# Local attention on one Trainium2 core: the bias of the exponentials computed on GpSimd instead of VectorE

## The edit

The product of maximum and norm leaves VectorE's tile function. It becomes a function `exp_bias` on GpSimd, called after the scaling of tile t-1's keys and before the addition for tile t. The wait for the Newton step's last product is dropped, since GpSimd made that product itself a step earlier.

```diff
@@ -1152,10 +1152,6 @@
                     sv = banks[:, 5:7, 0:256].rearrange("p e (c k) -> p e c k", c=4)
                     dve.tensor_reduce(fm[:, p, :, :].rearrange("p c e -> p e c"), sv, AX.X, ALU.max,
                                       negate=True).then_inc(A["m"], 1)
-                    need(A["nw"], 4 * j + 4, 4)
-                    need(A["m"], j + 1)
-                    dve.tensor_tensor(fb[:, p, :, :], fm[:, p, :, :], rn[:, p, 0:8].rearrange("p (c e) -> p c e", e=2),
-                                      ALU.mult).then_inc(A["bi"], 1)
                 if valid(t - 3, pairs):
...
+            def exp_bias(need, j, slot):
+                need(A["m"], j + 1)
+                pool.tensor_tensor(fb[:, slot, :, :], fm[:, slot, :, :],
+                                   rn[:, slot, 0:8].rearrange("p (c e) -> p c e", e=2), ALU.mult).then_inc(A["bi"], 1)
 
             def att_tile(need, t, s4):
                 p, q = s4 % 2, 1 - s4 % 2
@@ -1383,6 +1384,8 @@
                     x = qr[q][:, 1, :, :]
                     pool.tensor_tensor(x, x, rn[:, q, 8:16, None].to_broadcast([P, FH, DH]),
                                        ALU.mult).then_inc(A["sc"], 1)
+                if valid(t - 2, pairs):
+                    exp_bias(need, t - 2, p)
                 if valid(t, pairs):
                     need(A["f"], t - 1)
```

## The computation

```python
q = l2norm(q) * qs                      # norm over the 64 columns of a head
k = l2norm(k) * ksc
q, k = rotary_xpos(q, k)                # q * cos * scale + rotate_half(q) * sin * scale, ...
...
sim = jnp.einsum('bhwid,bhwjd->bhwij', 8.0 * bq, bk)
sim = jnp.where(mask, -jnp.finfo(sim.dtype).max, sim)
attn = jax.nn.softmax(sim, axis=-1)     # 8 heads, windows of 64
out = jnp.einsum('bhwij,bhwjd->bhwid', attn, bv)
x = x + o @ wo
```

## Where the time went without the edit

| what | value |
|---|---|
| time, median of 3 (lowest to highest) | 1167.89 us (1166.99 to 1172.68) |
| profiled execution: own time, span | 1173.45 us, 1171.6 us |
| busy: PE, DVE, ACT, POOL | 1076.0, 894.8, 885.6, 675.4 us |
| chain that ended last, by engine | PE 45%, POOL 19%, ACT 13%, issue 12%, DVE 9% |
| first to last start of the bias product (L1157) | 539.6 to 1082.4 us |

### Its profile

One profiled execution on the slowest core, in us unless ns is written; L12 is line 12 of the kernel. 1 busy time (PEld: TensorE's weight loads), 2 busy tenths in 40 slices (PEclk: granted clock), 3 DMA queues, 4 the chain that ended last, 5 costly groups with the idle time before them and its releaser, 6 DMA issues.

```text
span 1171.6 us, 32692 instructions
## 1 busy us (share of the span) xinstructions
PE 1076.0 (92%) x10680; PEld 950.6 (81%) x10680; DVE 894.8 (76%) x2180; ACT 885.6 (76%) x2695; POOL 675.4 (58%) x920
## 2 busy tenths in 40 slices
PE   6899999999999999977999999679869999998697
PEld 6899999999999999966888888568658888886586
DVE  4677778877777777677888888539678888886496
ACT  3788888888888888846999999723359999997432
POOL 4655555555555555347777777511268777776134
PEclk9999999999999999998999999969989999999999
DMA  9400000000010000001111111010011111110001
GB/s 205 100 2 1 2 0 0 0 0 0 0 42 0 0 0 1 2 18 36 29 31 30 28 27 27 14 39 5 4 45 35 30 27 27 31 28 16 1 18 55
DMA packets 75057, 28.01 MB, mean 24 GB/s; under 512 B 56883, under 2 KB 72925, under 8 KB 74846
## 3 DMA queue, kind: packets, MB, share of 16 engines
q1 hardware_dynamic: 73244, 26.53, 9.7%
q10 hardware_dynamic: 1730, 0.43, 0.2%
HBM read 12.30 MB, written 2.10 MB: 12 GB/s over the span
## 4 chain that ended last, share of the span: by engine, by line
PE 45%; POOL 19%; ACT 13%; issue 12%; DVE 9%; ACTq 1%; POOLq 1%; DVEq 0%
PE bank L477 7%; PE bank L504 6%; PE bank L459 6%; PE bank L666 6%; PE bank L493 5%; POOL qr L1392 4%; POOL XC L1392 4%; ACT Pr L775 4%; POOL Pf L1369 4%; PE bank L468 3%; ACT Pf L868 3%; PE bank L681 2%; PE bank L560 2%; DVE mx L968 2%; POOL XC L1384 2%
## 5 line engine op out<-in xcount | busy, mean ns | idle before, releaser
L1348 POOL TENSOR_TENSOR Pr<-Pr,rc 128x512 f32<-128x512 f32 x128 | 133.2, 1040 | 147.5 <-DVE rc L972 147.5
L775 ACT ACTIVATE Pr<-bank,mx 128x128 f32<-128x128 f32 x512 | 180.5, 369 | 9.8 <-DVE mx L968 9.6
L868 ACT ACTIVATE Pf<-bank,fb,rn 128x64 f32<-128x64 f32 x512 | 158.0, 419 | 14.7 <-DVE fb L1157 14.7
L560 PE MATMUL bank<-Whl,hTh 128*128 128x512 f32 x384 | 135.4, 435 | 6.6 <-DVE hTl L1147 6.6
L477 PE MATMUL bank<-KT,QP 128*128 128x128 f32 x1024 | 135.1, 275 | 0.4 <-ACT Pr L775 0.4
L477 PEld LDWEIGHTS bank<-KT,QP 128*128 128x128 f32 x1024 | 125.6, 191 | 0.9 <-ACT Pr L775 0.6
L758 ACT ACTIVATE QP<-bank 128x512 f32<-128x512 f32 x128 | 76.6, 599 | 64.8 <-PE bank L459 64.6
L1020 DVE TENSOR_TENSOR PTl<-bank,PTh 128x512 fp32r<-128x512 f32 x128 | 88.5, 691 | 37.9 <-ACT PTh L763 37.5
L775 ACT ACTIVATION_READ_ACCUMULATOR Pr<-bank,mx 128x1 f32 x512 | 106.8, 209 | 0.0
L1392 POOL TENSOR_TENSOR XC<-XC 128x512 f32<-128x512 f32 x64 | 80.8, 1281 | 23.0 <-DVE XC L1116 23.0
L891 ACT ACTIVATE QP<-bank,b1g 128x512 f32<-128x512 f32 (+1 forms) x48 | 33.0, 687 | 79.3 <-PE bank L666 79.3
(11 more groups left out here) (177 smaller groups left out, 3500.0 us busy)
## 6 DMA issues: line engine op xcount, KB each, us to landing
VX<-V SPq DMA_DIRECT2D x128, 64.0 KB, 2.2
yc<-XC SPq DMA_DIRECT2D x64, 32.0 KB
yc<-XC SPq DMA_DIRECT2D x128, 15.8 KB
XC<-in_ctx SPq DMA_DIRECT2D x1, 1664.0 KB, 21.2
XC<-in_x SPq DMA_DIRECT2D x1, 1664.0 KB, 24.4
out<-XC SPq DMA_DIRECT2D x3, 512.0 KB, 3.2
QP<-in_L_xattn_Wkv SPq DMA_DIRECT2D x1, 1024.0 KB, 7.9
XC<-in_L_ffn_wqkv SPq DMA_DIRECT2D x2, 512.0 KB, 3.7
```

Source lines behind the costliest of these rows:

```text
L560: last = nc.tensor.matmul(bank[bk][:, :], l[:, slot, :], r[:, col:col + 512], start=(k == 0), stop=(k == 2))
L775: last = act.activation(Pr[:, u4, i, :], sv[:, i, :], ACT.Exp, bias=mx[:, u4, i:i + 1], accum_out=sm[:, u4, i:i + 1])
L868: last = act.activation(Pf[:, p, c, e, :], bank[5 + e][:, c * SEQ:(c + 1) * SEQ], ACT.Exp, bias=fb[:, p, c, e:e + 1], scale=rn[:, p, 2 * c ...
L1348: pool.tensor_tensor(Pr[:, b4, :, :], Pr[:, b4, :, :], rc[:, b4, :, None].to_broadcast([P, 4, KEYS]), ALU.mult).then_inc(s_pn, 1)
```

## Forecast, written ahead of the run

ScalarE was taken as the engine that hardly rests in local attention, waiting only for the bias. Removing up to 14.7 us of wait, less 2 to 3 us, gave about 12 us less: 1156 us, range 1148 to 1167.

## Measured

The edit saved 1.1% of the run time.

The changed kernel took 1158.14 us (median of 7, 1152.66 to 1160.49); the kernel before, over 7 runs, 1168.15 us (1165.71 to 1174.91). The ratio is 0.9887 with a 95% interval of 0.986 to 0.9914, so it is faster by 1.1%, about 13 us by that ratio; the two medians differ by 10.0 us. The profiled execution of the changed kernel took 1154.64 us, with a span of 1152.4 us.

What follows compares the result with a forecast made beforehand.

Steps and rivals of the forecast that it cites:

- VectorE is held up while GpSimd's addition runs: Local attention's tile loop: VectorE's product is stretched by GpSimd's addition in roughly every second tile, 1.25 us against a 174 ns median.
- ScalarE loses about 0.6 us in such a tile: In the tile shown, ScalarE, free near 650.0 after its copy, started the exponentials only at 650.61, waiting for the bias.
- The sum of up to 14.7 us, less 2 to 3: ScalarE's whole wait for the bias, 14.7 us, should vanish; 2 to 3 us taken off, about 12 us less.
- the deduction's reason: Why 2 to 3 us were taken off: the loop through GpSimd has little slack, and other waits take up part.
- GpSimd can bear the product: The product adds 0.2 to 0.3 us of GpSimd time per tile, which fits in its idle 1.2 us per tile.
- The way to a slower result: GpSimd waits for VectorE's maximum before adding; if that loop sets the period, about 13 us more, 1180 us; slower: chance 0.07.
- VectorE's freed time isn't on the path: VectorE gains 37.8 us of busy time from losing the product, mostly not on the path.

## Review

### Why the prediction was right, but for one of its reasons

The main cause of the measured gain is that VectorE's small product no longer runs into GpSimd's long addition, so that ScalarE, which has hardly any other idle time in the local attention, no longer waits for the bias: that wait fell from 14.7 to 2.7 us, and the two attention stages became 15.4 us shorter. The kernel went from 1168.15 to 1158.14 us (ratio 0.9887, 0.986 to 0.9914); 1156 us was forecast, with 1148 to 1167 as the range.

- **VectorE is held up while GpSimd's addition runs.** This was read from one row: a product with a median of 174 ns that took 1.25 us when it began 0.05 us after the addition. In the trace of the kernel before, 22 of the 64 products took over 1 us, all 22 in alternate tiles of the steady stretch, and each of them ended 0.02 to 0.03 us after the first half of an addition did (GpSimd adds in two instructions, one right behind the other). With the product left on VectorE and the addition made to wait for it, the median was 168 ns and the kernel took 1159.25 us, beside 1172.4 us for the kernel before in the same set of runs. With the product left on VectorE and only its maximum moved to PSUM, all products took 166 to 168 ns, also the 25 that began inside an addition, and the kernel took 1154.63 us, again beside 1172.4 us. Both show that it is the meeting of the two, and the second that this product is held only while both its inputs lie in SBUF.
- **A rule that bears on it.** By the Trainium skill, "SBUF — State Buffer", section "SBUF: two separate sides", a VectorE instruction with two SBUF inputs and a GpSimd instruction that reads SBUF compete for one port pair, which the first to start keeps for its whole instruction while the other is blocked. The traces agree: 1.25 us is what was left of the addition's first half (1.28 us), and with one input in PSUM the product took 0.17 us at the same place.
- **ScalarE loses about 0.6 us in such a tile.** Before, two steps, one with and one without a held product, took 6.69 + 7.18 = 13.87 us; now two take 13.2 us. The trace suggests why the held steps come in alternation: late exponentials delay the next inverse norms and so the next addition. In the tile after a held one the product began at 642.64, just ahead of the addition at 642.75, and was free; in the next it began at 649.33, behind the addition at 649.28, and was held.
- **The sum of up to 14.7 us, less 2 to 3.** The wait fell by 12.0 us, the 12 us that were forecast, but that the two agree is partly luck, since the deduction's reason missed. The loop from the inverse norms over GpSimd to the exponentials and back, and other waits, were to take part of the gain back; in the steady tiles they took nothing. The 2.7 us that stay are 4 waits, in the first two tiles of each layer, and all 22 waits of the steady tiles are gone. Nor was 14.7 us the most that could be won: the two stages became 15.4 us shorter. Exponentials that don't wait start 0.10 us before the copy's end, and a tile that waits loses that as well, which no wait row counts: 2.3 us over 22 tiles. About 1.1 us more goes with the clock: one step early in the first layer took 7.83 us before and 6.73 us now, and in the kernel before TensorE's granted clock was 0.51 there (547.0 to 550.5 us), close to the lower of its two levels, 1.2 and 2.4 GHz, against 1.00 in the changed one; the same step of the second layer took 6.70 us in the kernel before. The timing's own interval, 10 to 16 us, holds both 12.0 and 15.4.
- **GpSimd can bear the product.** It costs 203 ns, 13.0 us in all, and came out of GpSimd's idle time, which fell from 76.9 to 47.0 us ahead of the Newton step. That is a fall of 29.9 us: 13.0 for the product, and most of the rest is the 15.4 us by which the stages became shorter.
- **The way to a slower result**, by which GpSimd would wait for VectorE's maximum and so set the period (1180 us), didn't come about: that wait came to 8.9 us, in 4 places, the first and last tile of each layer, not in each tile.
- **VectorE's freed time isn't on the path.** With a product of the same kind put back on VectorE, where it is held in 54 of 64 tiles and nobody waits for it, VectorE got 61.6 us more to do and the kernel took 1157.3 us, against 1158.14 without it.
- **How close the bias lies to the exponentials.** With the bias put between the two halves of GpSimd's addition, and so 1.28 us later, the step grew from 6.62 to 7.48 us and the kernel took 1207.47 us in its one run. The order chosen, bias ahead of the addition, is thus worth some 50 us against the other order on the same engine.
- **What stays open** is which engine limits the step now. From 600 to 700 us ScalarE is busy for 96.19 us and TensorE for 98.11; ScalarE's copy still waits for TensorE in every tile (25.1 us before, 23.3 now), while one of TensorE's waits for ScalarE fell from 9.3 to 4.5 us. No run changed the work of either alone.

### What to carry to other kernels

Here a small instruction whose maximum was seven times its median had been held. Where a profile shows such a pair, look at what runs on the other engines at its start, and note that this profile counted the holding as busy time of the instruction (a mean of 591 ns against a median of 174), and as a wait only at whoever needed its result. The product was freed by taking it to the other engine, by ordering the two, or by moving one input out of SBUF into PSUM; all three brought the same gain within their intervals. Being held was worth mending only where the next engine waited for the result (1157.3 us with a held product that nobody needs), and the place among the new engine's long instructions counted for more than the move itself (1158.14 us ahead of the addition, 1207.47 us inside it).

### What the runs showed of the hardware

A held product never waited longer than about one GpSimd instruction: the maximum was 1.30 us, and one half of the addition takes 1.28 us. In the tile of the kernel before, the product ended at 650.58, 0.02 us after the first half of the addition did (649.28 + 1.28), though the second half followed at once; so did all 22 long products there, and all 54 held ones in the kernel with the product that nobody needs, within 0.03 us.

In the attention's tiles, only the products of two SBUF tiles were stretched: the reduction over the exponentials in SBUF (one input) took 672 to 686 ns in all 64 tiles of the kernel before, though the addition ran beside it in 58 of them. That doesn't make one SBUF input safe for every instruction. In the MLP of the kernel before, VectorE's cast of a 128x512 tile (median 427 ns) took 1.47 us when it began 0.08 us after a GpSimd addition of 1.26 us. No run tested what held it.

```profile
1152.80 1.26 POOL L1414 TENSOR_TENSOR XC<-XC,X 128x512 f32<-128x512 f32 x1
1152.88 1.47 DVE L1193 CAST nTh<-YT 128x512 fp32r<-128x512 f32 x1
```

The MLP between the two attention stages, the same in all kernels, took 103.7 to 111.5 us in the six profiled executions, a scatter of more than half of the gain: 111.28 us in that of the kernel before, at a mean granted clock of 0.86 of the full 2.4 GHz, and 105.98 us at 0.94 in that of the changed one; with the added idle product 111.16 us at 0.86. A single pair of profiles therefore overstates the change, here by 5.3 us, unless the stages are compared one by one.
